# Gated cross-attention and grouped FFN on one core: GI in turns of 16, and the transposes of batches 2 and 3 by DMA

**Profiler page.** The page is one execution under the profiler, slowest core; times in us unless marked ns, Lnnn a source line. Parts: engine busy times, 40 slices in busy tenths (PEclk is TensorE's granted clock), DMA queues, the critical chain, the costliest instruction groups (busy, mean ns, idle before and its releaser), DMA issues.

```text
span 145.1 us, 3131 instructions
## 1 busy us (share of the span) xinstructions
PE 133.7 (92%) x1174; PEld 115.7 (80%) x1174; DVE 86.2 (59%) x208; ACT 64.4 (44%) x154; POOL 83.8 (58%) x107
## 2 busy tenths in 40 slices
PE   6488689889999899999999999999999999999982
PEld 6356478767888698888989889997998988888861
DVE  0058987986896589683667586547388232523322
ACT  4038675358676844334644234344333415332120
POOL 5383596105599969778456337546465634655570
PEclk9999999999999999999999999999999999999999
DMA  1999991001451000254200002540000156400002
GB/s 31 330 405 398 389 403 64 0 2 25 154 189 66 0 2 16 71 176 160 76 5 0 0 10 64 179 174 2 5 0 0 32 181 210 153 5 0 0 0 72
DMA packets 11375, 14.69 MB, mean 101 GB/s; under 512 B 1056, under 2 KB 8928, under 8 KB 11360
## 3 DMA queue, kind: packets, MB, share of 16 engines
q1 hardware_dynamic: 11072, 14.03, 27.4%
q10 hardware_dynamic: 288, 0.46, 1.1%
HBM read 13.08 MB, written 1.41 MB: 100 GB/s over the span
## 4 chain that ended last, share of the span: by engine, by line
PE 68%; DMA 7%; DVE 6%; ACT 6%; POOL 5%; issue 4%; SPq 1%; POOLq 1%; DVEq 0%; ACTq 0%
PE bank L300 16%; PE bank L302 16%; PE bank L301 16%; PE bank L432 5%; PE bank L342 4%; DMA tok_sb<-in_tok 4%; POOL act L858 3%; PE bank L319 3%; PE bank L310 2%; PE bank L326 2%; DMA rows<-scal_dram 2%; DMA scal_dram<-scalT 2%; ACT att L596 1%; PE bank L375 1%; POOL down_hl L849 1%
## 5 line engine op out<-in xcount | busy, mean ns | idle before, releaser
L858 POOL TENSOR_TENSOR act<-act,rows 128x512 f32<-128x512 f32 (+1 forms) x24 | 28.3, 1180 | 22.1 <-DVE act L1058 20.7
L864 POOL TENSOR_TENSOR a_lo<-act,a_hi 128x512 f16<-128x512 f32 (+1 forms) x24 | 26.1, 1089 | 14.5 <-ACT a_hi L678 14.5
L1054 DVE SCALAR_TENSOR_TENSOR act<-act,bank 128x512 f32<-128x512 f32 (+1 forms) x24 | 15.4, 640 | 30.6 <-ACT act L672 30.5
L678 ACT CAST a_hi<-act 128x512 f16<-128x512 f32 (+1 forms) x24 | 14.0, 583 | 35.4 <-POOL act L858 35.4
L300 PE MATMUL bank<-down_hl,a_hi 128*128 128x256 f16 x88 | 24.0, 272 | 0.7 <-POOL a_lo L864 0.5
L300 PE MATMUL bank<-xT_hi,up_hi 128*128 128x256 f16 x88 | 24.0, 273 | 0.0
L301 PE MATMUL bank<-xT_lo,up_hi 128*128 128x256 f16 x88 | 24.0, 273 | 0.0
L302 PE MATMUL bank<-xT_hi,up_lo 128*128 128x256 f16 x88 | 24.0, 273 | 0.0
L302 PE MATMUL bank<-xT_hi,gate_lo 128*128 128x256 f16 x88 | 24.0, 273 | 0.0
L300 PE MATMUL bank<-xT_hi,gate_hi 128*128 128x256 f16 x88 | 24.0, 273 | 0.0
L301 PE MATMUL bank<-xT_lo,gate_hi 128*128 128x256 f16 x88 | 24.0, 273 | 0.0
(11 more groups left out here) (120 smaller groups left out, 265.1 us busy)
## 6 DMA issues: line engine op xcount, KB each, us to landing
rows<-scal_dram SPq DMA_DIRECT2D x44, 128.0 KB
w<-in_weights SPq DMA_DIRECT2D x8, 352.0 KB, 7.7
tok_sb<-in_tok SPq DMA_DIRECT2D x8, 256.0 KB, 8.0
out<-tok_sb SPq DMA_DIRECT2D x8, 128.0 KB, 1.8
down<-in_downT SPq DMA_DIRECT2D x1, 896.0 KB, 11.8
down<-in_downT SPq DMA_DIRECT2D x1, 512.0 KB, 9.7
tok_sb<-in_tok SPq DMA_DIRECT2D x3, 128.0 KB, 9.4
scal_dram<-scalT SPq DMA_DIRECT2D x8, 44.0 KB
```

The source lines that it names most:

```text
L678: act.copy(a_hi[:, n % A_SLOTS, 0:width(n)], act32[:, n % SLOTS, 0:width(n)]).then_inc(s_ahi, 1)
L858: pool.tensor_tensor(act32[:, n % SLOTS, 0:wide], act32[:, n % SLOTS, 0:wide], by_row, ALU.mult).then_inc(s_a, 1)
L864: pool.tensor_tensor(a_lo[:, n % A_SLOTS, 0:wide], act32[:, n % SLOTS, 0:wide], a_hi[:, n % A_SLOTS, 0:wide], ALU.subtract).then_inc(s_alo, 1)
L1054: dve.scalar_tensor_tensor(act32[:, slot, 0:wide], act32[:, slot, 0:wide], 1.0, bank[GATE[r]][:, 0:wide], ALU.add, ALU.mult).then_inc(s_gp, 1)
```

**Starting point.**

- time, median of 3 runs: 146.82 us (146.75 to 147.39)
- profiled execution: time: 146.92 us
- profiled execution: span: 145.1 us
- TensorE matmul busy: 133.7 us (92%), 1174 instructions
- weight load (overlaps): 115.7 us (80%)
- VectorE busy: 86.2 us (59%)
- ScalarE busy: 64.4 us (44%)
- GpSimd busy: 83.8 us (58%)
- DMA moved: 14.69 MB in 11375 packets

**Computes.**

```python
# per batch; layernorm has no weights
query = ctx @ Wq.T + bq;  key = ctx @ Wk.T + bk            # 256 x 128
attention = softmax(query @ key.T)                         # 256 x 256
x = x + tanh(g_xattn) * (attention mixed with layernorm(x))
h = layernorm(x)
scores = softmax(h @ gate_w.T)                             # 64 experts
w_e = scores, kept at the 8 largest, else 0
flat = w_e[:, inv_map]                                     # 8 groups x 8 slots
scalar = flat.sum(-1)
soft = softmax(where(flat == 0, -1e9, flat), axis=-1)
xg = h[:, None, :] + einsum('ngi,ghi->ngh', soft, mask_up_w)
a = silu(einsum('ngh,gih->ngi', xg, gate_proj_w)) * einsum('ngh,gih->ngi', xg, up_proj_w)
y = einsum('ng,ngh->nh', scalar, einsum('ngi,ghi->ngh', a, down_proj_w))
x = x + tanh(g_ffn) * y
```

**Change tried.**

1. The rows of the gate and up weights and of the down weights are put into another order by the host: 16 inner columns of group 0, 16 of group 1, 2 and 3, and again, then the same for groups 4 to 7. Each partition of a chunk then belongs to the same group in chunks 0 to 4, in chunk 5 (half and half) and in chunks 6 to 10, so that three tiles of scalars serve a batch where there were eleven. The scalars go to DRAM by one transfer and come back by three. The means' blocks (mu) are formed with each group's 16-column runs as strided columns, in pieces of 256, 448, 320 and 384 columns.
2. In batches 2 and 3 the attention and the normalised x are split into fp16 halves before they are transposed, and the DMA transposes them from SBUF to SBUF, as it does the stacked softmax. The attention's product with x is taken as three fp16 products (mix_pieces) where it was one fp32 product.
3. The weights' loads, the expert map (now part of misc) and the order of the work on all engines are changed; the warm-up has 24 matmuls for 26. The last batch's units keep their loop.

The diff, cut; the order of the loads, the orders of ScalarE, VectorE and GpSimd, the declarations of the tiles and the renamed views are left out.

```diff
-PIECES = 4
-PIECE = GI // PIECES
-BLOCK = 16
-BLOCKS = GI // BLOCK
-Q = P // BLOCK
+
+TURN = 16
+RUN = SG * TURN
+
+STARTS = (0, 2 * P, EDGE, 8 * P, GI)
+PIECES = len(STARTS) - 1
+WIDEST = max(b - a for a, b in zip(STARTS, STARTS[1:]))
+
+
+TURNS = P // TURN
+KINDS = 3
 SLOTS, A_SLOTS, ROW_SLOTS = 3, 4, 2
 
+BY_DMA = 2
+
 K_ID, K_NEG, K_IOTA, K_TILE, K_END = 0, P, P + 1, P + 2, P + 2 + TB
-MISC_END = K_END + KD * 2 * E
+MISC_END = K_END + KD * 2 * E + E
+K_INV = MISC_END - E
...
+def kind_of(c):
+
+    return 0 if c < SPLIT else 1 if c == SPLIT else 2
+
+
 def piece_of(column):
-    return column // PIECE
+    return sum(column >= first for first in STARTS[1:])
+
+
+def turns():
+
+    run, turn, i = np.meshgrid(np.arange(GI // RUN), np.arange(SG), np.arange(TURN), indexing="ij")
+    runs = GI // RUN // 2
+    group, inner = run // runs * SG + turn, run % runs * TURN + i
+    return (group * INNER + inner).reshape(-1)
...
             def scalar_rows(b):
 
                 sp.wait_ge(s_scTc, b + 1)
-                for t in range(TB):
-                    sp.dma_start(scal_dram[b, :, t * P:(t + 1) * P].rearrange("(g r) t -> g r t", g=G),
-                                 scalT[t * G:(t + 1) * G, b:b + 1, :].to_broadcast([G, INNER // BLOCK, P])
-                                 ).then_inc(s_scD, 16)
-                sp.wait_ge(s_scD, 16 * TB * (b + 1))
-                for i in range(UNITS):
-                    if b >= ROW_SLOTS:
-                        sp.wait_ge(s_a, UNITS * (b - ROW_SLOTS) + i + 1)
-                    for c in chunks_of(i):
-                        sp.dma_start(rows[:, b % ROW_SLOTS, c, :],
-                                     scal_dram[b, c * Q:(c + 1) * Q, :].rearrange("q (a t) -> q a t", a=1)
-                                     .to_broadcast([Q, BLOCK, L])).then_inc(s_rows[b % ROW_SLOTS][i], 16)
+                sp.dma_start(scal_dram[b].rearrange("r (t n) -> (r t) n", t=TB), scalT[:, b, :]).then_inc(s_scD, 16)
+                sp.wait_ge(s_scD, 16 * (b + 1))
+                if b >= ROW_SLOTS:
+                    sp.wait_ge(s_a, UNITS * (b - ROW_SLOTS + 1))
+                for kind in range(KINDS):
+                    first = kind * TURNS // 2
+                    sp.dma_start(rows[:, b % ROW_SLOTS, kind, :],
+                                 scal_dram[b, first:first + TURNS, :].rearrange("r (a t) -> r a t", a=1)
+                                 .to_broadcast([TURNS, TURN, L])).then_inc(s_rows[b % ROW_SLOTS][kind], 16)
+
+            def transpose_x(b):
+
+                sp.wait_ge(s_x2hi, b + 1)
+                sp.wait_ge(s_x2lo, b + 1)
+                sp.dma_start(xT[:, b, :, :, :].rearrange("p h k (t n) -> p (h k t) n", n=P),
+                             xh2_hl[:, b - BY_DMA, :, :, :, :].rearrange("p h k t n -> p (h k t n)"), transpose=True
+                             ).then_inc(s_x2D[b], 16)
+
+            def transpose_att(b):
+
+                sp.wait_ge(s_athi, TB * (b - BY_DMA + 1))
+                sp.wait_ge(s_atlo, TB * (b - BY_DMA + 1))
+                sp.dma_start(attT_hl[:, b - BY_DMA, :, :, :].rearrange("p h k (t n) -> p (h k t) n", n=P),
+                             att_hl[:, b - BY_DMA, :, :, :, :].rearrange("p h k t n -> p (h k t n)"), transpose=True
+                             ).then_inc(s_atD[b], 16)
+
+            def transpose_stack(b):
+
+                sp.wait_ge(s_stkhi, b + 1)
+                sp.wait_ge(s_stk, b + 1)
+                sp.dma_start(stkT[:, b, :, :].rearrange("p s (t n) -> p (s t) n", n=P),
+                             stk[:, b, :, :, :].rearrange("p s t n -> p (s t n)"), transpose=True
+                             ).then_inc(s_stD[b], 16)
 
             def store(b):
                 for t in tiles(b):
...
                     i.then_inc(s_xm, 1)
 
+            def mix_pieces(b):
+
+                pe.wait_ge(s_atD[b], 16)
+                pe.wait_ge(s_xrlo, b - BY_DMA + 1)
+                att, x = attT_hl[:, b - BY_DMA], xr_hl[:, b - BY_DMA]
+                for t in range(TB):
+                    m = slice(t * P, (t + 1) * P)
+                    for k in range(KD):
+                        i = split_mm(mix_out(b, t), x[:, 0, k, m], x[:, 1, k, m], att[:, 0, k, :], att[:, 1, k, :],
+                                     k == 0, k == KD - 1)
+                    i.then_inc(s_xm, 1)
+
+            def wait_x(b):
+                if b < BY_DMA:
+                    pe.wait_ge(s_x2lo, b + 1)
+                else:
+                    pe.wait_ge(s_x2D[b], 16)
+
+            def wait_stack(b):
+                if b < BY_DMA:
+                    pe.wait_ge(s_stTc, b + 1)
+                else:
+                    pe.wait_ge(s_stD[b], 16)
+
             def xh2_transpose(b):
...
-                for h in range(2):
-                    g = 2 * p + h
-                    dst = bank[MU_BANK[n % 2]][:, h * INNER:(h + 1) * INNER]
-                    cols = slice(g * INNER, (g + 1) * INNER)
+                first = p // 2 * SG
+                for g in range(first, first + SG):
+                    def turns_of(tile):
+                        return tile.rearrange("p (r g i) -> p r g i", g=SG, i=TURN)[:, :, g - first, :]
+
+                    dst = turns_of(bank[MU_BANK[n % 2]][:, 0:size(p)])
                     for k in range(KD):
-                        pe.matmul(dst, pad_window(k, g), w_hi[w][:, k, cols], start=(k == 0), stop=False)
-                        i = pe.matmul(dst, pad_window(k, g), w_lo[w][:, k, cols], start=False, stop=(k == KD - 1))
+                        pe.matmul(dst, pad_window(k, g), turns_of(w_hi[w][:, k, columns(p)]), start=(k == 0), stop=False)
+                        i = pe.matmul(dst, pad_window(k, g), turns_of(w_lo[w][:, k, columns(p)]),
+                                      start=False, stop=(k == KD - 1))
                 i.then_inc(s_mup, 1)
 
             def chunk_x(n, w, j, start):
...
                 if n % UNITS == 0:
-                    pe.wait_ge(s_x2lo, b + 1)
+                    wait_x(b)
                 for j in range(len(chunks_of(n % UNITS))):
                     chunk_x(n, w, j, True)
                     if n % UNITS == 0 and j == 0:
-                        pe.wait_ge(s_stTc, b + 1)
+                        wait_stack(b)
...
             project(0)
+            project(1)
             energy(0)
-            project(1)
+            energy(1)
             att_transpose(0)
-            energy(1)
             mix(0)
             mu_block(0, 0)
+            mu_block(0, 1)
             att_transpose(1)
-            mu_block(0, 1)
+            mix(1)
             xh2_transpose(0)
-            mix(1)
+            logits(0)
             early_x(0, 1)
-            logits(0)
-            mu_block(1, 0)
+            early_x(1, 1)
+            we_transpose(0)
             early_x(0, 0)
-            early_x(1, 0)
-            we_transpose(0)
             gather(0)
             xh2_transpose(1)
+            mu_block(1, 0)
             mu_block(1, 1)
             scalar_transpose(0)
-            early_x(1, 1)
-            mu_block(2, 0)
+            early_x(1, 0)
             stack_transpose(0)
             project(2)
+            logits(1)
+            mu_block(2, 0)
+            early_soft(0, 0)
+            early_soft(1, 0)
             mu_block(2, 1)
-            early_soft(0, 0)
             early_soft(0, 1)
-            logits(1)
             early_soft(1, 1)
             mu_block(3, 0)
-            early_soft(1, 0)
-
+
+            mu_block(3, 1)
             unit(2, 0)
-            unit(3, 0)
             unit(2, 1)
+            unit(3, 1)
             energy(2)
             we_transpose(1)
-            mu_block(3, 1)
-            unit(3, 1)
+            unit(3, 0)
+            unit(4, 1)
+            gather(1)
+            unit(4, 0)
+            unit(5, 0)
             down(0)
-            unit(4, 0)
-            gather(1)
-            att_transpose(2)
-            unit(4, 1)
             down(1)
-            unit(5, 1)
-            unit(5, 0)
             scalar_transpose(1)
-            mix(2)
+            mix_pieces(2)
             down(2)
             stack_transpose(1)
+            unit(5, 1)
+            project(3)
+
+            unit(6, 0)
+            unit(7, 0)
+            unit(6, 1)
+            unit(7, 1)
+            energy(3)
             down(3)
-
-            for n in range(UNITS, N_UNITS):
-                b, i = n // UNITS, n % UNITS
+            logits(2)
+            unit(8, 0)
+            unit(9, 0)
+            down(4)
+            we_transpose(2)
+            down(5)
+            unit(8, 1)
+            gather(2)
+            unit(9, 1)
+            unit(10, 0)
+            unit(10, 1)
+            mix_pieces(3)
+            down(6)
+            unit(11, 1)
+            unit(11, 0)
+            down(7)
+            down(8)
+            scalar_transpose(2)
+            unit(12, 1)
+            unit(12, 0)
+            unit(13, 0)
+            unit(13, 1)
```

(307 more changed lines are left out.)

279 lines of the change are left out of this document (118 added, 161 removed).

**Effect.** The kernel now needs 4.4% less time.

The kernel after takes 140.47 us (median of 4, 140.11 to 141.83) against 147.1 us (146.75 to 147.68) before: ratio 0.9562, 95% interval 0.9489 to 0.9635, or 6.4 us less.

A forecast was written before the change was run, and what follows sets the result against it. The prediction took TensorE as the bound from 50 us on: 146.8 - 3.0 (matmuls removed) - 0.5 (scalars' transfers) + 0.5 (waits for DMA transposes) = 143.8 us, between 140.8 and 147.8.

The forecast's parts named there:

- The front: First chain: project(1) ahead of energy(0) costs about 1 us, which the fuller queue later should give back.
- TensorE's matmuls taken away in batches 2 and 3: Transposes and fp32 product of attention and x leaving TensorE save 1.51 us a batch, 3.0 us in two batches.
- The mean blocks: On TensorE: same total of columns in more and narrower matmuls, counted as even.
- The DMA transposes: Between energy(2) and its product: some 7 us with casts, about 8 us of TensorE work queued; 0.5 us of waits allowed.
- The scalars' transfers: Way to DRAM and back, on the front's chain: fewer transfers save 0.5 us of TensorE's 0.68 us idle at 45-50 us.
- a second projection ahead of the first energy: In the first chain, project(1) ahead of energy(0): about 1 us, which the fuller queue later should give back.

**Why the forecast had the direction and missed the size.**

The kernel became 6.4 to 6.6 us faster (147.1 to 140.47 us) where 3.0 us were forecast (146.8 to 143.8). The main cause is a sum of two terms that do not touch each other. In the body, from the stack transpose of batch 0 to the last unit, TensorE bounds the time: it has 3.29 us less to do and 0.98 us less to wait, 4.27 us in the traced executions. The front before it is 2.92 us shorter there, mostly because the expert map's broadcast left the head of SyncE's queue: by the times of three more kernels that move is worth 2 to 3 us. The two terms add up to the 7.2 us of span, 0.6 to 0.8 more than the times differ; the traced execution of the kernel after has the shortest span of its four.

- **TensorE's matmuls taken away in batches 2 and 3: right.** The forecast took 3.0 us from the rows of the transposes and the fp32 product and let them count in full. Counted from start to start in the two traces, what left the body is 3.13 us: 1.86 for the transposes of attention and x, 0.83 for the product, 0.44 for the stack. Busy time there fell from 104.59 to 101.30 us, 3.29 us, near this only on balance: the new order also moved 0.66 us of mean blocks from the front into the body, and some 0.8 us of pauses too short to show as idle went. With 28 matmuls (3.05 us) put into the kernel after, the time rose by 2.7 us, to 143.15, and the body by 3.58 us. The mean blocks were counted as even, and are: 4.9 us before and 5.0 after over the whole kernel.
- **The DMA transposes: near in price, too careful in the wait.** Taken from the nearest transfers (2.6 to 2.7 us), they land after 3.1 us, and TensorE waits for none in the body, where 0.5 us was allowed. Beside the trace: the Trainium skill, Advanced Engine Details and Errata, section X-Bar Transpose (TRN2), says that transposing DMAs are as fast as plain ones. For small transfers the trace agrees only roughly: the 128 KB stack transpose took 3.2 us from issue to landing, a plain 128 KB store of the output 2.3 us.
- **The scalars' transfers: the direction right, by luck.** The forecast gave three tiles for eleven 0.5 us, out of 0.68 us that TensorE was idle between 45 and 50 us. But 0.54 us of that idle time ended with the routing of batch 1, not with the scalars. TensorE's idle time in the body did go, 0.98 us in all, under a new order of the work that no run tested by itself. What three tiles are worth lies in the queue: with eleven in the kernel after, the time was 2.0% longer, because SyncE spent 6.82 us issuing them ahead of a transpose, which went out 0.87 us later and took 1.8 us longer to land, and TensorE waited 2.6 us for it.
- **The front: the failed step.** Beside the scalars, the forecast had only a cost there, about 1 us for a second projection ahead of the first energy, which it took as given back later; so the first chain stood in the sum with nothing. The expert map's move into another load was part of the change and got no price. The map was a broadcast of 256 bytes to 128 partitions, 32 KB, first in SyncE's queue. With it the load of the first operands, issued by ScalarE at the same 0.72 us, landed at 5.90 us, without it at 4.24 us. The kernel before with nothing but the map moved into the misc load took 144.46 us for 147.42, ratio 0.9794 (0.9746 to 0.9841), its front 3.05 us shorter and its body unchanged; the kernel after with the broadcast first again took 143.37 us for 140.47; and with the broadcast seventh in the queue 140.65 us, as without. So a term that stood at nothing is worth 2 to 3 us. The rest of the miss is in the body, 4.27 us where the sum had 3.0: no wait for the transposes came, and more idle time went than was counted. The row that would have told it was there before: TensorE idle for 1.81 us behind that one load, at the start of a chain without slack.

How the two queues meet is stated by the Trainium skill, DMA: Bandwidth & Descriptors, section Issuing engines are not separate DMA queues: transfers from all issuing engines run on the same 16 DMA engines and interleave. The traces agree: a transfer of SyncE's held back one of ScalarE's by 1.7 us.

What stays open is how much of the front is the broadcast alone. The later landing explains 1.3 to 1.9 us, and where two traces are alike in TensorE's clock (the kernel after with the broadcast first and seventh), it moves the end of the front by 1.4 us. A further part lies in TensorE's pace: in the traced execution of the kernel before, TensorE ran at half pace until 11.9 us, in that of the kernel after until 6.2 us, and in that of the kernel before without the broadcast at full pace from the first projection on. With the broadcast first in the kernel after it ran at full pace as well, so the broadcast does not decide this by itself; whether it makes it likelier no run shows. The new order of the front was not separated either. The transposes alone, on TensorE in a well-made order of the kernel after, were not priced: with them put back where they seemed to fit, TensorE waited 4.4 us for VectorE and the kernel was slower than before (ratio 1.0111).

**What to carry to other kernels.**

Price every line of a diff that touches the first microseconds, also the housekeeping: here what lands first starts a chain that nothing later makes up for, and a small broadcast cost nothing behind the first large loads and 2 to 3 us ahead of them. Where one engine is full from some point on, cut the trace there: what its matmuls lose counts in full, and the front adds to it. When work moves to a DMA queue, count what stands ahead of it there: here three transfers for eleven kept the transposes by DMA from coming late. And before two fronts are compared, see whether TensorE ran them at the same pace.

**What the runs showed of the hardware.**

The broadcast did not fill the DMA engines. Busy time from 2 to 4 us, before and then after (the last two columns are the DMA share and GB/s):

```profile
2.00:3.00 1.00, 1.00 (x12) 1.00 (x11) 0.00 (x0) 0.99 (x2) 0.42 (x1) 1.00 0.36 49
3.00:4.00 1.00, 1.00 (x11) 0.86 (x9) 0.00 (x0) 0.14 (x1) 0.00 (x0) 1.00 0.39 132
```
```profile
2.00:3.00 1.00, 1.00 (x12) 1.00 (x11) 0.00 (x0) 0.99 (x2) 0.43 (x1) 1.00 0.81 228
3.00:4.00 1.00, 0.92 (x9) 0.65 (x7) 0.00 (x0) 0.14 (x1) 0.00 (x0) 1.00 1.05 388
```

They were less than half busy with it at the head, at 49 and 132 GB/s for 228 and 388. In the packets of the trace of before, the broadcast's 128 pieces of 256 bytes run from 1.74 to 5.00 us, though each takes 15 ns; what kept them apart no row shows. Issuing costs too: eleven row transfers took SyncE 6.82 us, 0.62 us each.

TensorE's pace at the start varied: the same eight passes of the first two projections took 2.94 us in the kernel after and 1.99 us with the broadcast first or seventh. That is the clock, although the views show 1.00 there: the traces hold no record of the granted clock before 11.87 us in the kernel before, 6.23 us in the kernel after, 4.05 us in the kernel before without the broadcast, and 4.32 and 3.97 us in the kernel after with the broadcast first and seventh, and the view writes 1.00 where it has none. Up to that moment fp32 passes of 256 columns start 0.43 us apart, from then on 0.22 us; the warm-up's fp16 matmuls of 128 columns, 0.107 us apart in every run, are at 1.2 GHz by their 1.2 columns per ns, and the 256 columns in 0.109 us later at 2.4 GHz. So the first 12 passes of the kernel before ran at the lower level, about the first 4 of the kernel after, and none in the other three.

The clock also fell once in the front, with the broadcast first and with it seventh. With it seventh, TensorE had been idle for 2.22 us, from 17.87 to 20.08 us, and the granted clock (third column from the end) stood at 0.50, the level of 1.2 GHz, from 21.0 us on:

```profile
18.00:20.00 2.00, 0.00 (x0) 0.00 (x0) 1.93 (x7) 0.65 (x2) 1.67 (x3) 1.00 1.05 416
20.00:22.00 2.00, 1.92 (x26) 1.60 (x27) 1.20 (x5) 0.70 (x4) 1.66 (x7) 0.76 0.89 334
22.00:24.00 2.00, 2.00 (x11) 1.44 (x10) 1.93 (x11) 0.00 (x0) 1.72 (x4) 0.50 0.13 48
```

The kernel after was idle for the same 2.22 us, from 18.68 to 20.90 us, and kept 1.00: the length of the pause alone did not decide it.
